# Five transformer layers as one program per engine, with a new issue order in the 16-head cross attention

**Profile.** The page is one execution under the profiler, slowest core; times in us unless marked ns, Lnnn a source line. Parts: engine busy times, 40 slices in busy tenths (PEclk is TensorE's granted clock), DMA queues, the critical chain, the costliest instruction groups (busy, mean ns, idle before and its releaser), DMA issues. The chain is left out here.

```text
span 1359.6 us, 30342 instructions
## 1 busy us (share of the span) xinstructions
PE 1223.5 (90%) x9768; PEld 948.6 (70%) x9776; DVE 805.8 (59%) x1822; ACT 651.4 (48%) x1374; POOL 555.4 (41%) x794
## 2 busy tenths in 40 slices
PE   6899999979998676998887799999999999999998
PEld 4666666757775343786665478888888788888886
DVE  3777777656775786456887774444444444444443
ACT  4755555525453787453444533443334343334442
POOL 3244444347774332345777423333333233333332
PEclk9999999989998898799999899999999999999999
DMA  8100000000000000210000033333333343333331
GB/s 276 50 17 15 15 15 8 1 1 2 0 0 0 1 0 0 71 55 1 1 0 1 24 111 120 109 108 108 108 108 115 103 142 108 108 108 114 116 110 58
DMA packets 34042, 81.88 MB, mean 60 GB/s; under 512 B 4357, under 2 KB 11525, under 8 KB 33993
## 3 DMA queue, kind: packets, MB, share of 16 engines
q1 hardware_dynamic: 32952, 80.21, 17.8%
q10 hardware_dynamic: 1040, 1.05, 0.2%
HBM read 78.87 MB, written 2.38 MB: 60 GB/s over the span
## 5 line engine op out<-in xcount | busy, mean ns | idle before, releaser
L2157 POOL TENSOR_TENSOR sw<-sg,wb 128x512 f32<-128x512 f32 x136 | 176.3, 1296 | 398.5 <-ACT sg L2056 383.5
L2111 DVE TENSOR_TENSOR a<-sw,ps 128x512 f32<-128x512 f32 x136 | 93.4, 687 | 235.0 <-POOL sw L2157 234.9
L2061 ACT ACTIVATE ah<-a 128x512 fp32r<-128x512 f32 x136 | 85.9, 632 | 285.9 <-DVE a L2111 277.0
L1984 PE MATMUL ps<-Hh,wh 128*128 128x512 f32 x544 | 215.8, 397 | 3.2 <-DVE wl L2097 2.7
L1986 PE MATMUL ps<-Hh,wl 128*128 128x512 f32 x544 | 213.7, 393 | 0.0
L1985 PE MATMUL ps<-Hl,wh 128*128 128x512 f32 x544 | 212.9, 391 | 0.0
L632 ACT ACTIVATE Pr<-ps,mx 128x256 f32<-128x256 f32 x256 | 107.6, 497 | 91.6 <-DVE mx L536 91.5
L2115 DVE TENSOR_TENSOR al<-a,ah 128x512 fp32r<-128x512 f32 x136 | 94.1, 692 | 61.9 <-ACT ah L2061 58.5
L542 DVE COPY PT<-ps 128x512 f32<-128x512 f32 x128 | 88.3, 690 | 62.6 <-PE ps L395 62.6
L1984 PEld LDWEIGHTS ps<-Hh,wh 128*128 128x128 f32 x544 | 102.5, 188 | 26.0 <-issue 4.2
L1986 PEld LDWEIGHTS ps<-Hh,wl 128*128 128x128 f32 x544 | 102.7, 189 | 24.1
(11 more groups left out here) (233 smaller groups left out, 2479.4 us busy)
## 6 DMA issues: line engine op xcount, KB each, us to landing
wb<-token_weights SPq DMA_DIRECT2D x66, 512.0 KB, 3.6
raw<-in_ew SPq DMA_DIRECT2D x68, 384.0 KB, 3.0
cx<-in_ctxT SPq DMA_DIRECT2D x16, 256.0 KB, 2.6
cT<-in_ctxT SPq DMA_DIRECT2D x16, 256.0 KB, 2.5
X<-in_x SPq DMA_DIRECT2D x1, 1536.0 KB, 7.6
wqkv<-in_wqkv SPq DMA_DIRECT2D x2, 768.0 KB, 5.6
raw3g<-in_wg SPq DMA_DIRECT2D x1, 1024.0 KB, 5.1
raw3u<-in_wu SPq DMA_DIRECT2D x1, 1024.0 KB, 7.1
```

Of the source, the lines that this page charges most:

```text
L1984: eng.matmul(ps[:, bank, :], wh[:, u, w], HhT[:, c, cols], start=(c == 0), stop=False)
L2111: eng.tensor_tensor(a[:, tt, :], sw[:, tt, :], ps[:, UB[tt], :], ALU.mult).then_inc(m_a, 1)
L2157: eng.tensor_tensor(sw[:, tt, :], sg[:, tt, :], wb[:, u, tt * UT:(tt + 1) * UT], ALU.mult).then_inc(m_sw, 1)
```

**Starting point.**

| | before |
|---|---|
| time, median of 3 runs | 1363.73 us |
| the profiled execution's own time | 1361.37 us |
| its span in the profile | 1359.6 us |
| TensorE busy | 1223.5 us (90%) |
| VectorE busy | 805.8 us (59%) |
| ScalarE busy | 651.4 us (48%) |
| GpSimd busy | 555.4 us (41%) |
| mean granted TensorE clock | 0.962 of full speed |

**Reference program.**

```python
x1 = cross attention, 16 heads of 16: Q from x, K and V from ctx, softmax, then Wo      # layer 0
x2 = causal self attention, 16 heads of 16, with projection                             # layer 1
x3 = quantised FFN: silu(bitlinear(h, Wg)) * bitlinear(h, Wu), then bitlinear(., Wd)    # layer 2
     # bitlinear: activations rounded to 127 steps of the row's maximum, weights to -1, 0, 1
x4 = cross attention, one head of 256                                                   # layer 3
x5 = causal self attention, 16 heads, no projection                                     # layer 4
x6 = 32 routed experts (8 of them for each token) and two shared ones, inner width 128  # layer 5
```

**Patch.** The five layers ahead of the experts become generators, one per engine, in a single block. Each yields twice: once behind its opening and once ahead of its tail. `in_turn` strings them together so that the opening of a layer stands ahead of the tail of the layer before; waits on the older layer's semaphores guard the PSUM banks that both use. The two self attentions share their buffers, and their PSUM banks and those of the quantised layer are numbered anew. In the first layer the order of the instructions on TensorE, VectorE and ScalarE changes. In the quantised layer the transposes read the rounded values in f32, the rounding constant is taken off in the evictions, and the residual addition goes to GpSimd, behind a scaled copy on ScalarE. Lines that only change their indentation, and the vector and scalar orders of the first layer, are left out.

```diff
-def pipeline(eng, body, once=None):
...
 def long_pipeline(eng, body, once=None):
     body(-1, 1, True, False, False, False, 1)
+    yield
     body(0, 0, True, True, False, False, 1)
...
     body(NPAIR - 1, 1, False, True, True, True, 0)
+    yield
     body(NPAIR, 0, False, False, True, True, 0)
     body(NPAIR + 1, 1, False, False, False, True, 0)
+def in_turn(eng, *layers):
+    programs = [layer(eng) for layer in layers]
+    next(programs[0])
+    for this, following in zip(programs, programs[1:]):
+        next(this)
+        next(following)
+        for _ in this:
+            pass
+    for _ in programs[-1]:
+        pass
...
+            @block.tensor
+            def _(eng):
+                in_turn(eng, *(layer["tensor"] for layer in (cross, causal2, ffn, single, causal5)))
...
 # cross_heads, tensor: body
-            if mid:
-                scores(i, u, 0)
             if tail:
+                mix(i - 1, v, 2)
+                turn(i - 1, 7)
+            if front:
+                normed(i + 1, v)
+                kproj(i + 1, v, 0)
+            if mid:
+                turn(i, 0)
+            if tail:
                 mix(i - 1, v, 3)
-            if front:
-                kproj(i + 1, v, 0)
-                normed(i + 1, v)
-            if mid:
-                turn(i, 0)
             if front:
                 vproj(i + 1, v, 0)
-            if tail:
-                mixed(i - 1)
             if mid:
                 turn(i, 1)
+            if tail:
+                mixed(i - 1)
             if front:
                 qproj(i + 1, v)
             if mid:
                 turn(i, 2)
+                scores(i, u, 1)
+                turn(i, 3)
                 mix(i, u, 0)
             if front:
                 vproj(i + 1, v, 1)
             if mid:
-                turn(i, 3)
-                scores(i, u, 1)
+                turn(i, 4)
                 mix(i, u, 1)
             if tail:
                 tail2(i - 1, v)
             if mid:
-                turn(i, 4)
-            if tail:
-                tail3(i - 1, v)
-            if mid:
                 turn(i, 5)
             if front:
                 kproj(i + 1, v, 1)
+            if tail:
+                tail3(i - 1, v)
             if mid:
                 turn(i, 6)
-                mix(i, u, 2)
-                turn(i, 7)
+            if front:
+                scores(i + 1, v, 0)
...
 # quantised_ffn, scalar
-                eng.activation(aq[:, u, :], ar[:, u, :], ACT.Identity, bias=rnd[:, 1:2]).then_inc(f_aq, 1)
-                eng.activation(aqT[:, u, :, :], ps[:, AT, :].bitcast(BF16), ACT.Copy).then_inc(f_ate, 1)
+            eng.activation(aqT[:, u, :, :], ps[:, AT:AT + 2, :], ACT.Identity, bias=rnd[:, 1:2]).then_inc(f_ate, 1)
+        def scaled(t, u):
+            eng.activation(y[:, u, :], ps[:, OB, 0:DIM], ACT.Copy, scale=dq2[:, u, :]).then_inc(f_y, 1)
 # quantised_ffn, vector to gpsimd
-                eng.scalar_tensor_tensor(out=X[:, t, :], in0=ps[:, OB, 0:DIM], scalar=dq2[:, u, :],
-                                         in1=X[:, t, :], op0=ALU.mult, op1=ALU.add).then_inc(s_xdone, 1)
+            eng.tensor_tensor(X[:, t, :], X[:, t, :], y[:, u, :], ALU.add).then_inc(s_xdone, 1)
```

More of the change, by code:

```diff
@@ L260, in local @@
                     nc.sbuf_tensor(f"{name}_{number[0]}", list(shape), dt))
[L261 to L276, removed]
+                return [layer(nc, ctx, env, *args) for layer, *args in layers]
+        with ExitStack() as stack:
+            env["self"] = self_buffers(lambda name, shape, dt=F32: stack.enter_context(
+                nc.sbuf_tensor(name, list(shape), dt)))
+            cross, = local((cross_heads,))
+            causal2, = local((self_heads, 2))
+            ffn, single = local((quantised_ffn,), (cross_single,))
+            causal5, = local((self_heads, 5))
         with nc.Block() as block:
@@ new lines, in scalar, with exps, q_out, k_out @@
+    def scalar(eng):
+        g["give"](eng, "scalar")
+        def exps(i, k):
+            eng.wait_ge(c_max, NS * i + k + 1)
+            reach(eng, c_t, NS * i + k - 3)
+            for b in range(2):
+                ins = eng.activation(Pr[:, k % NP, b, :], ps[:, k % NP, b * CTX:(b + 1) * CTX], ACT.Exp,
+                                     bias=mx[:, k % NP, b:b + 1])
+            ins.then_inc(c_exp, 1)
+        def q_out(i, u):
+            eng.wait_ge(c_q, i + 1)
+            reach(eng, c_qbd, i - 1)
+            eng.activation(Qs[:, u, :, :], ps[:, FB, 0:DIM], ACT.Copy, scale=SCALE).then_inc(c_qe, 1)
+        def k_out(i, u, m):
+            eng.wait_ge(c_k, 2 * i + m + 1)
+            reach(eng, c_s, NS * (i - 1))
+            eng.activation(KT[:, u, m, :], ps[:, FA, :], ACT.Copy).then_inc(c_ke, 1)
+        def cx_high(i, u, ld):
+            eng.wait_ge(c_ld[u], 16 * ld)
+            reach(eng, c_k, 2 * (i - 1))
+            eng.activation(cxh[:, u, :], cx[:, u, :], ACT.Copy).then_inc(c_cxh, 1)
+        def v_out(i, u, m):
+            eng.wait_ge(c_v, 2 * i + m + 1)
+            reach(eng, c_pv, NG * (i - 1))
+            eng.activation(V[:, u, 2 * m:2 * m + 2, :, 0:HD],
+                           ps[:, FA, :].rearrange("p (t n d) -> p t n d", t=2, d=HD),
+                           ACT.Copy).then_inc(c_ve, 1)
+        def o_out(t):
+            eng.wait_ge(c_pv, NG * t + NG)
+            reach(eng, c_ot, t)
+            eng.activation(OS[:, :], ps[:, OB, :], ACT.Copy).then_inc(c_os, 1)
+        def ot_out(t, u):
+            eng.wait_ge(c_t2, t + 1)
+            reach(eng, c_wo, t - 1)
+            eng.activation(OnT[:, u, :, :], ps[:, FB, 0:DIM], ACT.Copy).then_inc(c_t2e, 1)
+        def weight_part(n):
+            eng.wait_ge(q_ld, 48)
+            if n:
+                eng.wait_ge(q_part, n)
+            eng.activation(absw[:, :], raw3[n][:, :, :].rearrange("p c n -> p (c n)"), ACT.Abs,
+                           accum_out=part[:, n:n + 1]).then_inc(q_part, 1)
+        def body(i, u, front, mid, tail, late, ld):
+            v = 1 - u
+            if opening(i):
+                cx_high(0, 0, 1)
+            if mid:
+                exps(i, 0)
+                exps(i, 1)
+            if front:
+                ln_act(eng, 0, i + 1, v, FB)
+                k_out(i + 1, v, 0)
+            if tail:
+                o_out(i - 1)
+            if mid:
+                exps(i, 2)
+            if front:
+                v_out(i + 1, v, 0)
+            if tail and known(i, 2):
+                weight_part(0)
+            if mid:
+                exps(i, 3)
+            if front:
+                q_out(i + 1, v)
+            if further(i):
+                cx_high(i + 2, u, ld if u else ld + 1)
+            if tail and known(i, 2):
+                weight_part(1)
+            if mid:
+                exps(i, 4)
+                exps(i, 5)
+            if front:
+                v_out(i + 1, v, 1)
+            if tail:
+                ot_out(i - 1, v)
+            if mid:
+                exps(i, 6)
+            if tail and known(i, 2):
+                weight_part(2)
+            if mid:
+                exps(i, 7)
+            if front:
+                k_out(i + 1, v, 1)
+        eng.wait_ge(g["s_wkv"], 16)
+        eng.activation(wkvh[:, :], wkv[:, :], ACT.Copy).then_inc(c_w, 1)
+        yield from long_pipeline(eng, body)
@@ new lines, in tensor, with opened, settled, scores @@
+    def tensor(eng):
+        g["give"](eng, "tensor")
+        def opened(eng):
+            if layer == 2:
+                eng.wait_ge(s_w1, late)
+                eng.wait_ge(g["c_exp"], 8 * NPAIR)
+                eng.wait_ge(g["c_ke"], 2 * NPAIR)
+                eng.wait_ge(g["c_ve"], 2 * NPAIR)
+            else:
+                eng.wait_ge(ln_hT, g["lnt"][3] + NPAIR)
+                eng.wait_ge(g["d_qe"], 2 * NPAIR)
+                eng.wait_ge(g["d_ce"], NPAIR)
+                eng.wait_ge(g["d_exp"], NPAIR)
+        def settled(eng):
+            if layer == 2:
+                eng.wait_ge(g["c_te"], 8 * NPAIR)
+                eng.wait_ge(g["c_on"], NPAIR)
+                eng.wait_ge(s_xdone, given(s_xdone) + NPAIR)
+            else:
+                eng.wait_ge(g["d_te"], NPAIR)
+                eng.wait_ge(g["d_ue"], NPAIR)
+        def scores(i, u, k):
+            if k == 0:
+                eng.wait_ge(a_qe, given(a_qe) + 2 * i + 2)
+            eng.wait_ge(a_kbd, given(a_kbd) + 4 * i + 2 * k + 2)
+            eng.wait_ge(a_m, given(a_m) + 2 * i + k)
+            eng.nop(nofuse=True)
+            for b in range(2):
+                for r in range(2):
+                    rows = slice(64 * r, 64 * r + 64)
+                    ins = eng.matmul(ps[SEQ * b:SEQ * (b + 1), SB[r], 0:4 * SEQ],
+                                     Qs[rows, u, k, SEQ * b:SEQ * (b + 1)], Kbd[rows, u, k, b, :],
+                                     start=True, stop=True, tile_position=(64 * r, SEQ * b))
+            ins.then_inc(a_s, 1)
+        def turn(i, u, k):
```

(347 more changed lines are left out.)

1742 lines of the change are left out of this document (671 added, 1071 removed).

**After the run.** Faster: a run takes 3.1% less time than it did.

The kernel after takes 1321.53 us (median of 4 runs, 1319.58 to 1321.95), against 1363.16 us before in the same comparison: a ratio of 0.9693, 95% interval 0.9676 to 0.9710, so 41.6 us less. In the profile of the kernel after, TensorE is busy for 92% of a span 42 us shorter.

The account below looks back on a forecast made before the run. TensorE was taken to bound four of the five layers where the change acts, ScalarE and VectorE the quantised one. Savings of 37, 7 and 8 us sum to 52: 1363.7 - 52 = 1312 us, range 1294 to 1336 us.

Parts of the forecast that it names:

- What bounds the kernel: Where the change acts, TensorE sets the pace in four of five layers, ScalarE and VectorE passes in the quantised one.
- The borders, 37 us: Four borders between layers: idling and low clock cost 53 us; early openings and no joint stop recover 70%, 37 us.
- The quantised layer, 7 us: Quantised layer: aq pass goes, residual addition moves to GpSimd; 0.45 us a pair saved, times 16: 7 us.
- The 16-head order, 8 us: First layer's instruction order: of about 23 us of TensorE waits ahead of probability transposes, a third goes, 8 us.
- The warning in the prediction: On the first layer's order: an order moves waits more often than it removes them, so only a third was counted.
- The way to the other side: Early scores wait for the last exponential: 56 us lost against 44 saved, 1376 us; slower by over 0.2% chance 0.05.
- The sum: Whole kernel: savings at borders, in the quantised layer and from the first layer's order total 52 us, giving 1312 us.

**Why the prediction was right in its total and wrong in two of its terms.**

The main cause of the gain is two parts of nearly equal size. The new instruction order of the first layer is worth 17.7 us: with that order alone undone the kernel took 1340.4 us (0.9823 of the kernel before, against 0.9693 for the whole change), and a pair of that layer took 16.9 instead of 15.2 us. Measured in five blocks instead of one program the order is worth 21.5 us (1356.2 us with both undone, 0.9959 of the kernel before, against the 0.9801 of the five blocks alone). Joining the five layers into one program with openings ahead of tails is worth 14.7 us: with the five blocks put back the kernel took 1339.2 us, 0.9801 of the kernel before. Measured on the old order it is worth 18.5 us (0.9959 against 0.9823). The quantised layer and what goes with it gave 5.6 us.

- *What bounds the kernel: TensorE in four layers, VectorE and ScalarE in the quantised one.* This held where the change acted. The first layer's pairs shortened by what TensorE no longer waited for, at full clock in both kernels, and the quantised layer's by what its two engines no longer did. For the last self attention it is not shown: over 102 us of its steady part after the change VectorE is busy for 88.2 us and TensorE for 87.4, and that part did not change.
- *The borders, 37 us.* The prediction priced idle time and low clock in four windows around the borders at 53 us and took 70% of it. This step failed: the price was read fairly, but the 70% had no row behind it. In windows of the same lengths 36 us of loss remain after the change, so 31% came back, and by the runs 14.7 to 18.5 us. The reason given, openings ahead of tails and no joint stop, was right in its second half, and the first half is not shown. The openings' place gave some 3 to 5 us, not told from nothing (with every layer issued to its end first the kernel took 1326.3 us, 0.9714 against 0.9693, and the intervals overlap). Dropping the joint stop is worth 11.9 us on the new order. It shows at the border ahead of the single-head layer above all, where the half clock lasted 27.3 us in the kernel before, 41.0 us with the stops put back and 10.2 us after the change. What remains is the tail itself. Issued whole behind the next opening, its steps still wait for each other. At the end of the first layer TensorE's waits in the kernel after, 268.4 to 278.1 us, are (instruction, what it waited for, us, times, longest):

```profile
PE ps L406 <- DVE PT L552: 1.4, 1, 1.4
PE ps L222 <- DVE On L564: 0.8, 1, 0.8
PE ps L421 <- DVE PT L552: 0.8, 1, 0.8
PE ps L430 <- ACT OS L670: 0.7, 1, 0.7
PE ps L485 <- ACT OnT L675: 0.5, 1, 0.5
```

  These are 4.2 us of waits, the opening stands ahead of them and fills none, and the clock is at half for 6.8 us from 274.9 us on. That spreading the opening between the steps of the tail would fill them was not tried.
- *The quantised layer, 7 us.* Near enough: 5.6 us (2.6 to 8.5) measured with everything else of the change undone. Its pairs are 0.35 us shorter where 0.45 us was estimated.
- *The 16-head order, 8 us.* The prediction took a third of some 23 us of waits ahead of the transposes. This step was mis-sized: the order gave 17.7 us. The row that it started from holds 370 transposes, 32 to a pair, in 195 us, so a pair took 16.9 us and not the 15.5 it scaled by, which makes the 23 us 25. The waits fell from 18.3 us to 6.8 us over 12 pairs, by nearly two thirds and not by one. And the price of a wait was more than the idle time in its row: over eight pairs TensorE's idle time fell by 8.5 us and its busy time by 5.4 us more with the same instructions, because those that follow each other without a wait overlap in the records. The warning in the prediction, that an order moves waits more often than it removes them, is what a part of the order does: with the score moves alone on the old order the wait went from the exponentials to the mixes, the products behind the transposes, and the time stayed (1335.7 us; ratio 0.9825 against 0.9823 without them).
- *The way to the other side, scores that are issued earlier and hold up everything behind them, 1376 us.* It did not come about: no wait stands ahead of the scores in the first layer after the change. Its reverse is real. With the scores issued late and the rest of the new order kept the kernel took 1382.7 us, since VectorE's copies wait behind row maxima that wait for the scores.
- *The sum.* 52 us were forecast and 41.6 came. The borders were put about 20 us too high and the order 10 us too low; the total stayed within the range because these two errors have opposite signs, not because each term was known. That is luck as far as the total goes.

**What to carry to other kernels.**

Price a border between stages by its own chain: what still waits inside the tail after the move, and for how long the clock stays low, rather than by a share of everything lost there. An issue order across three in-order engines is one object: judge it by the wait that each engine's next instruction would stand behind, and undo or try it as a whole, for a piece of it can gain nothing measurable alone and cost 61 us when it alone is taken out. When waits go, look at how long the engine is busy in all, overlaps counted once, as well as at the idle time of the row.

**What the runs showed of the hardware that was not expected.**

The granted clock can stay at half through a long stretch in which TensorE's records leave no idle time. With the joint stops put back it stood at 0.50 for 41.0 us over the start of the single-head layer, and for 28 us of those TensorE shows 28.00 us busy. The Trainium skill says in "TensorE: Matmul & The Clock Gate", section "What's actually happening", that "the default state is throttled, and activity releases the throttle"; this trace agrees only in part: TensorE's records, whose ends are modelled, were busy throughout those 28 us, and the clock stayed at half until 550.6 us. Why it stayed is open.

The length of the half clock varies between runs of one kernel, and the time with it: of four runs with the joint stops one took 1334.05 us at a mean granted clock of 0.976 and one 1341.70 us at 0.964; of thirteen runs of the kernel before, the ends were 1355.86 us at 0.971 and 1366.15 us at 0.959. It also varies between kernels with the same instructions at a border: from the second layer's fourteenth pair to the quantised layer's fourth that stretch took 47.8 us after the change and 43.1 us with the first layer's old order put back, where the half clock at that border did not appear. A difference of five microseconds in one profile of such a border is therefore not evidence by itself.
